# Q's back scan moved into the gather stage of a graph network kernel, begun from fetched Q rows

### Which function is being tuned?

```python
Q = _ln(h @ Wq[i], gq[i], bq[i])
K = _ln(h @ Wk[i], gk[i], bk[i])
qi = Q[src]
kj = K[dst]
score = (qi * kj).sum(-1) + 0.1 * (edge_attr * qi[:, :RBF]).sum(-1) + logm[dst]
smax = jax.ops.segment_max(score, src, num_segments=N)
es = jnp.exp(jnp.minimum(score - smax[src], 20.0))
denom = jax.ops.segment_sum(es, src, num_segments=N)
alpha = es / (denom[src] + 1e-10)
m = h[dst] @ Wm[i]
aggi = jax.ops.segment_sum(alpha[:, None] * m, src, num_segments=N)
```

### What was edited?

`qk_step` stores Q to memory as well. `edge_step` takes in the scan: at its start GpSimd fetches, for each partition, the Q row at the partition's first segment end. From these rows the carry between the partitions is formed, and each column's scan begins with its carry as initial value, so no repair follows. `segment_scan` with `back=True` is no longer called. The gathers land in six slots rather than two (four of them in `hz`), the loops of ScalarE and VectorE over the chunks are unrolled, and the load of the digits in layer 1 moves into `edge_step`. Where the first segment ends is found once, in `make_slots`. Core of the diff:

```diff
@@ make_slots
+ link(v.tensor_copy(scanf[:], pos_i[:]))
+ link(v.scalar_tensor_tensor(scanf[:], is_end[:], -65536.0, scanf[:], ALU.mult, ALU.add))
+ link(v.tensor_reduce(col[:, 0:1], scanf[:], AX.X, ALU.min))
+ link(v.tensor_scalar(col[:, 1:2], trail[:, 0:1], -65536.0, 65536.0, ALU.mult, ALU.add))
+ link(v.tensor_tensor(col[:, 0:1], col[:, 0:1], col[:, 1:2], ALU.add))
+ link(v.tensor_copy(first_end[:], col[:, 0:1]))
@@ new function
+ def scan_from_first_ends(v, s):
+     link = Chain(v, s["s_chain"])
+     rev = slice(None, None, -1)
+     v.wait_ge(s["s_first"], 16)
+     link(v.tensor_scalar(tmp[:, 1, 0:1], trail[:, 0:1], -1.0, 1.0, ALU.mult, ALU.add))
+     link(v.tensor_scalar(col[:, 0:H], bufC[:, 0, 0, :], tmp[:, 1, 0:1], None, ALU.mult))
+     link(v.tensor_copy(tmp[:, 0, 0:H], trail[:, 0:1].to_broadcast([P, H])))
+     v.sem_inc(s["s_dve"], 1)
+     v.wait_ge(s["s_pe"], 1)
+     link(v.tensor_copy(row[0:H, 0, :], ps[0][0:H, 0:P]))
+     link(v.tensor_copy(row[0:H, 1, :], ps[1][0:H, 0:P]))
+     link(v.memset(row[0:H, 2, :], 0.0))
+     link(v.tensor_tensor_scan(row[0:H, 2, 0:P - 1][:, rev], row[0:H, 1, 1:P][:, rev], row[0:H, 0, 1:P][:, rev], 0.0, ALU.mult, ALU.add))
+     v.sem_inc(s["s_dve"], 1)
+     v.wait_ge(s["s_pe"], 2)
+     link(v.tensor_copy(col[:, 0:H], ps[2][:, 0:H]))
+     v.sem_inc(s["s_dve"], 1)
+     for c in range(H):
+         g = G[:, rev, c]
+         v.tensor_tensor_scan(g, same_next[:, rev], g, col[:, c:c + 1], ALU.mult, ALU.add).then_inc(s["s_scan"], 1)
+     v.wait_ge(s["s_scan"], H)
@@ qk_step, SyncE
  sp.dma_start(tiles(d_kh)[:, bass.ds(n * CH, CH), 0:H], bufC[:, b % 2]).then_inc(st[b % 2], 16)
+ sp.dma_start(tiles(d_q)[:, bass.ds(n * CH, CH), :], G[:, bass.ds(n * CH, CH), 0:H]).then_inc(s["q_rows"], 16)
  if not last:
      load(n + RING, b)
...
+ sp.wait_ge(s["q_rows"], NCH * 16)
@@ edge_step
+ SLOTS = 6 if scored else 2
+ landing = [bufA[:, 0], bufA[:, 1], hz[:, 0], hz[:, 1], hz[:, 2], hz[:, 3]]
@@ edge_step, GpSimd
+ if scored:
+     pool.indirect_dma_start(bufC[:, 0, 0, :], None, d_q[:, :],
+                             bass.IndirectOffsetOnAxis(ap=first_end[:, 0:1], axis=0)).then_inc(s["s_first"], 16)
  for n in range(NCH):
-     b = n % 2
-     if n >= 2:
-         pool.wait_ge(s["e_cp"], n - 1 + START)
+     b = n % SLOTS
+     if n >= SLOTS:
+         pool.wait_ge(s["e_cp"], n - SLOTS + 1 + START)
@@ edge_step, VectorE
+ scan_from_first_ends(v, s)
+ if digits is not None:
+     pairs_digits(v, s, digits)
@@ the layers
- segment_scan(H, back=True, digits=1 if layer == 1 else None)
- edge_step(half=half)
+ edge_step(half=half, digits=1 if layer == 1 else None)
```

More of the change, by code:

```diff
@@ L135, in gnn_kernel @@
         d_h = d_kh[:, H:2 * H]
+        d_q = dram("q_rows", [NP, H])
         d_x1 = dram("x1_rows", [NP, H])
@@ L195, in gnn_kernel @@
         primer = sb("primer", [16, 4])
+        first_end = sb("first_end", [P, 1], I32)
         pair_i = dist_cw[:, :, :].rearrange("p a j -> p (a j)").bitcast(I32).rearrange("p (j a) -> p j a", a=2)
@@ L1514, in qk_step @@
         def qk_step(part=None):
-            s = phase(nc, ["q_ld0", "q_ld1", "q_ld2", "q_ld3", "q_st0", "q_st1", "q_tr", "q_mm", "q_sq", "q_var", "q_root", "q_chain", "q_achain", "o_sc"],
+            s = phase(nc, ["q_ld0", "q_ld1", "q_ld2", "q_ld3", "q_st0", "q_st1", "q_tr", "q_mm", "q_sq", "q_var", "q_root", "q_chain", "q_achain", "q_rows", "o_sc"],
                       ["q_done", "q_cp", "q_read"])
@@ L1643, in qk_step, with edge_step @@
             end_phase(nc, s)
-        def edge_step(table=None, half=None):
-            s = phase(nc, ["e_ld0", "e_ld1", "e_g0", "e_g1", "e_chain", *PAIR_SEMS], ["e_done", "e_cp"])
-            ld, g = [s["e_ld0"], s["e_ld1"]], [s["e_g0"], s["e_g1"]]
+        def edge_step(table=None, half=None, digits=None):
+            s = phase(nc, ["e_ld0", "e_ld1", "e_g0", "e_g1", "e_g2", "e_g3", "e_g4", "e_g5", "e_chain", "o_ld", "s_first", *PAIR_SEMS, *SCAN], ["e_done", "e_cp"])
             scored = table is None
+            SLOTS = 6 if scored else 2
+            ld, g = [s["e_ld0"], s["e_ld1"]], [s[f"e_g{n}"] for n in range(SLOTS)]
+            landing = [bufA[:, 0], bufA[:, 1], hz[:, 0], hz[:, 1], hz[:, 2], hz[:, 3]]
             with nc.Block() as block:
@@ L1654, in _ @@
                     def _(sp):
+                        if digits is not None:
+                            pairs_loads(sp, s, digits)
                         with sp.Fori(0, IT) as it:
@@ L1670, in _ @@
                             if scored:
-                                pool.indirect_dma_start(bufA[:, b, t, :], None, d_kh[:, :], far).then_inc(g[b], 16)
+                                pool.indirect_dma_start(landing[b][:, t, :], None, d_kh[:, :], far).then_inc(g[b], 16)
                             else:
@@ L1676, in _ @@
                 def _(act):
[L1677 to L1684, removed]
+                    for n in range(NCH):
+                        b = n % SLOTS
+                        act.wait_ge(g[b], (n // SLOTS + 1) * (16 * CH))
+                        if scored:
+                            act.wait_ge(s["e_done"], n + 1 + START)
+                        rows = landing[b][:, :, H:2 * H] if scored else bufC[:, b]
+                        act.copy(G[:, n * CH:(n + 1) * CH, 0:H], rows).then_inc(s["e_cp"], 1)
                 @block.vector
@@ L1691, in _, with scores @@
                         return
-                    def scores(at, b, landed, loaded):
-                        q_row, k_row = tmp[:, :, H:2 * H], bufA[:, b, :, 0:H]
+                    scan_from_first_ends(v, s)
+                    if digits is not None:
+                        pairs_digits(v, s, digits)
+                    def scores(at, b, slot, landed, loaded):
+                        q_row, k_row, k_part = tmp[:, :, H:2 * H], landing[slot][:, :, 0:H], landing[slot][:, :, 0:RBF]
                         link(v.tensor_tensor(q_row, G[:, at, 0:H], bcm(gb[:, 0, :]), ALU.mult))
                         link(v.tensor_tensor(q_row, q_row, bcm(gb[:, 2, :]), ALU.add))
-                        v.wait_ge(g[b], landed)
+                        v.wait_ge(g[slot], landed)
                         link(v.tensor_tensor(k_row, k_row, bcm(gb[:, 1, :]), ALU.mult))
@@ L1701, in scores @@
                         v.wait_ge(ld[b], loaded)
-                        link(v.scalar_tensor_tensor(bufA[:, b, :, 0:RBF], bufB[:, b, :, 0:RBF], 0.1, bufA[:, b, :, 0:RBF], ALU.mult, ALU.add))
+                        link(v.scalar_tensor_tensor(k_part, bufB[:, b, :, 0:RBF], 0.1, k_part, ALU.mult, ALU.add))
                         link(v.tensor_tensor(tmp[:, :, 0:H], k_row, q_row, ALU.mult))
@@ L1705, in scores @@
                         v.sem_inc(s["e_done"], 1)
[L1706 to L1714, removed]
-                    for n in range(NCH):
[L1716 to L1721, removed]
+                    if half is not None:
+                        pairs_one_hot(v, s, 0)
+                        pairs_one_hot(v, s, 1)
+                    for n in range(NCH):
+                        if half is not None:
+                            for t in range(n * CH, (n + 1) * CH):
+                                pairs_rank(v, s, t)
+                        scores(slice(n * CH, (n + 1) * CH), n % 2, n % SLOTS, (n // SLOTS + 1) * 16 * CH, n // 2 * 16 + 16)
+                    if half is not None:
+                        pairs_places(v, s, half)
+                if scored:
                     @block.tensor
                     def _(pe):
-                        pairs_products(pe, s, half)
+                        scan_carries(pe, s, H)
+                        if half is not None:
+                            pe.wait_ge(s["s_dve"], 3)
+                            pairs_products(pe, s, half)
             end_phase(nc, s)
```

### Where does the old version spend its time?

The page is one execution under the profiler, slowest core; times in us unless marked ns, Lnnn a source line. Parts: engine busy times, 40 slices in busy tenths (PEclk is TensorE's granted clock), DMA queues, the critical chain, the costliest instruction groups (busy, mean ns, idle before and its releaser), DMA issues. The chain is left out here.

```text
span 10405.3 us, 83397 instructions
## 1 busy us (share of the span) xinstructions
PE 3644.6 (35%) x18993; PEld 2866.0 (28%) x18993; DVE 5394.4 (52%) x14229; ACT 1601.6 (15%) x2816; POOL 5615.5 (54%) x5506
## 2 busy tenths in 40 slices
PE   7661774812343463434620066000700001420044
PEld 3551552502211452114620065000700001420044
DVE  8665554376777667786663486536822003100333
ACT  1440111312100231002310034000300000100011
POOL 1651777710276764767637500473077673767376
PEclk9785775555666566665655557555555555555555
DMA  1331224224221242212422124121331112221233
GB/s 49 106 107 51 78 80 67 51 36 81 58 52 37 39 74 58 51 36 41 76 53 51 36 54 92 36 52 25 72 64 44 17 20 62 60 40 20 59 67 71
DMA packets 1742964, 577.79 MB, mean 56 GB/s; under 512 B 1635222, under 2 KB 1675686, under 8 KB 1742246
## 3 DMA queue, kind: packets, MB, share of 16 engines
q1 hardware_dynamic: 1567014, 407.49, 18.2%
q0 software_dynamic: 175744, 168.14, 8.6%
HBM read 396.28 MB, written 178.90 MB: 55 GB/s over the span
## 5 line engine op out<-in xcount | busy, mean ns | idle before, releaser
L1671 POOL DMA_INDIRECT bufA<-k_h_rows,far_idx x1568 | 1617.2, 1031 | 2075.9 <-PEq L1651 815.8
L1310 POOL DMA_INDIRECT bufA<-scanned_rows,end_idx x784 | 757.0, 966 | 495.0 <-issue 248.7
L1496 PE MATMUL psw<-ident,hz 128*96 128x128 f32 x2352 | 527.8, 416 | 1167.2 <-DVEq L1354 1166.8
L1022 PE MATMUL psm<-ident,col 128*49 128x128 f32 (+2 forms) x12 | 5.2, 432 | 2352.6 <-DVEq L1001 2352.6
L1509 PEld LDWEIGHTS psm<-wz,xT 96*128 96x128 f32 x4704 | 803.7, 269 | 60.8 <-issue 60.1
L1509 PE MATMUL psm<-wz,xT 96*128 96x48 f32 x4704 | 811.9, 350 | 21.9 <-ACT xT L1455 20.9
L997 DVE TENSOR_TENSOR_SCAN G<-same_prev,G 128x392 f32 x343 | 297.7, 947 | 1006.2 <-PEq L110 1006.2
L1496 PEld LDWEIGHTS psw<-ident,hz 128*96 128x96 f32 x2352 | 445.7, 198 | 1202.9 <-issue 1182.4
L1022 PEld LDWEIGHTS psm<-ident,col 128*49 128x49 f32 (+2 forms) x12 | 1.7, 139 | 2354.4 <-DVEq L1001 2354.4
L851 POOL DMA_INDIRECT edges_by_src<-G,slot_i x392 | 381.9, 974 | 451.1 <-DVE slot_i L802 332.2
L1699 DVE TENSOR_TENSOR bufA<-bufA,gb 128x672 f32<-128x672 f32 x112 | 96.7, 864 | 923.5 <-DMA bufA<-k_h_rows,far_idx 923.5
(11 more groups left out here) (362 smaller groups left out, 11713.3 us busy)
## 6 DMA issues: line engine op xcount, KB each, us to landing
k_h_rows<-bufC SPq DMA_DIRECT2D x252, 336.0 KB
hz<-k_h_rows SPq DMA_DIRECT2D x224, 336.0 KB
bufD<-edges_by_src SPq DMA_DIRECT2D x140, 280.0 KB
hz<-low_digits_by_tile SPq DMA_DIRECT2D x28, 896.0 KB
hz<-keys_by_tile SPq DMA_DIRECT2D x28, 896.0 KB, 8.0
bufA<-k_h_rows,far_idx POOLq DMA_INDIRECT x1568
scanned_rows<-G SPq DMA_DIRECT2D x2, 9604.0 KB
hz<-slot_rows SPq DMA_DIRECT2D x56, 336.0 KB
```

The costliest lines, as they stand in the source:

```text
L1310: pool.indirect_dma_start(bufA[:, b, t, 0:HC], None, d_seg[:, :], bass.IndirectOffsetOnAxis(ap=end_idx[:, at:at + 1], axis=0)).then_inc(g[ ...
L1496: last = pe.transpose(psw[0:2 * H, q, (t % 4) * P:(t % 4 + 1) * P], hz[:, b, t, :], ident[:])
L1671: pool.indirect_dma_start(bufA[:, b, t, :], None, d_kh[:, :], far).then_inc(g[b], 16)
```

### How long did it take before?

| what | value |
|---|---|
| time, median of 3 runs | 10425.05 us (10417.58 to 10437.82) |
| the profiled execution: its own time, its span | 10406.97 us, 10405.3 us |
| granted TensorE clock, mean over the span | 0.595 |
| VectorE (DVE) busy | 5394.4 us, 52% of the span |
| GpSimd (POOL) busy | 5615.5 us, 54% of the span |
| `edge_step`, gathers from `k_h_rows`, all layers | 1568, mean 1031 ns |
| idle of VectorE before the first operation on gathered K rows | 923.5 us, over 112 chunks |
| layer 0's projection (2530 to 2692 us): waits of TensorE for loads of h | 34.9 us, 20 times |
| bytes moved by DMA | 577.79 MB |

### What was predicted before the run?

The scan stage was taken to hold the gathers back 87.2 us per layer, with gathers setting the pace behind it. Saving 87 - 12 - 4 - 20 = 51 us per layer, 204 over four, less 3, gave 10220 us, between 10120 and 10330.

### Faster or slower?

The edit saved 1.7% of the run time.

| | time, median | runs |
|---|---|---|
| before | 10424.33 us | 10417.58 to 10437.82, 4 runs |
| after | 10251.19 us | 10234.58 to 10255.74, 4 runs |

The ratio is 0.9829 with a 95% interval of 0.9812 to 0.9846: 173 us faster. The profiled execution of after took 10253.17 us, its span 10251.5 us.

A forecast was written before the change was run, and what follows sets the result against it.

The forecast's parts named there:

- Nearly all of the 87 us per layer between scan and gathers can go: Between projection and gathers: dropping the repair and starting gathers beside the scan removes nearly all of 87.2 us per layer.
- the 4 us that were set aside for fetching the Q rows and landing the last store: Before the gathers: one more transfer for the Q rows and the last Q store's landing cost about 4 us per layer.
- Gathers beside a scan are slower, 12 us per layer: In the gather stage: gathers slow down beside the scan, so 45 us of scanning costs about 12 us per layer.
- The repair stops GpSimd and its removal makes the overlap clean: In layer 0's other scan: beside the repair only 2 indirect transfers went in 40 us; the change drops that repair.
- The projection pays 20 us per layer for the Q store: In the projection: half as many packets again, the store ahead of the next load; estimated 20 us per layer.
- The rival that the prediction named, a queue saturated by 192-byte pieces: In the projection: Q's store lengthens each by 90 us, about 10500 us; slower by over 0.2% had chance 0.06.
- The sum: Over a layer's three stages: 87 - 12 - 4 - 20 = 51 us saved per layer, 204 us over four.

### Why was the prediction right?

The prediction was 10220 us, 204 us less; the kernel took 10251 us, 173 us less, inside the range of 10120 to 10330 us. The main cause of the measured outcome is that the gathers no longer wait for the scan: with the changed kernel's gathers made to wait for the last scan, the time was 10379.7 us, 128.5 us more than with the overlap. The two parts of the change can be set side by side (us; the kernel before has two landing slots, the three others six):

| | with the repair, no Q store | without the repair, with Q store |
|---|---|---|
| scan in front of the gathers | 10423.3 | 10379.7 |
| scan beside the gathers | 10271.9 | 10251.2 |

Down a column the overlap gives 151.4 and 128.5 us; along a row, dropping the repair at the price of the Q store gives 43.6 and 20.7 us. Most of the gain is the overlap's in either case; the 20.7 us are no more than the runs of one kernel scatter. Dropping the repair gives so little only because the Q store takes most of it back: with the scan beside the gathers, the kernel without repair took 10142.5 us when the Q store was left out (its carries then come from rows of K, with the same work) and 10156.9 us when it stood behind the next load, 129 and 115 us under the kernel with the repair.

**Nearly all of the 87 us per layer between scan and gathers can go: right.** The stretch from the projection's last reduction to the first gather fell by 82.2 to 84.3 us in the four layers. That is the 87 us less the 4 us that were set aside for fetching the Q rows and landing the last store. Six landing slots were enough: no idle time between two gathers in these stages passed 0.5 us. Fewer slots were not tried.

**Gathers beside a scan are slower, 12 us per layer: right in kind, a little small.** 24 gathers went beside the scan at about 1.85 us each rather than 1.25, which is 14 us. Against the kernel whose gathers wait for the scan, the overlap made the stretch from first to last gather 12.8, 14.1, 14.4 and 14.6 us longer, much the same in every layer. Against the kernel before it grew by 8.6, 10.0, 16.4 and 19.5 us, 13.6 on average. That layers 2 and 3 lost some 9 us more than layers 0 and 1 is therefore for the most part not the scan's doing: with the gathers held back they lost 6 to 9 us more too. What does it is not settled.

**The repair stops GpSimd and its removal makes the overlap clean: right.** With the repair put beside the gathers, one indirect transfer lasted 37.33 us, against 0.94 us right behind. The Trainium skill, page "SBUF — State Buffer", section "SBUF: two separate sides", says that a VectorE operation with two SBUF inputs and a GpSimd operation that reads SBUF exclude each other for a whole instruction. For the repair the trace agrees, and goes further: 37.33 us are some 44 operations of 0.84 us each, so GpSimd was shut out over a whole train of them. Beside the scan, which also has two SBUF inputs, a transfer took 1.55 us against 0.95 us, so there GpSimd is slowed but not shut out for long. What makes the two differ was not tried.

**The projection pays 20 us per layer for the Q store: right for the store; a part that goes with TensorE's clock was missing.** The stage grew by 23.6 to 27.3 us, 25.5 on average and 102 us in all. With the store left out the four projections were 83 us shorter, 20.7 us per layer (16 to 21 us in the three layers where the granted clock was alike, within 0.01), and the whole kernel took 10142.5 us, 109 us less. The other 19 us, 4.8 per layer, stayed without the store. They go with a lower granted clock of TensorE: projections without a Q store took 151.9 to 154.3 us at 0.83 to 0.85 and 159.4 to 164.0 us at 0.75 to 0.80. Why the clock was lower is open. With the store kept but issued behind the next load the kernel took 10156.9 us, 94 us less than the kernel after. So most of the price was set, as the prediction argued, by the store standing ahead of the load that TensorE waits for. The rival that the prediction named, a queue saturated by 192-byte pieces, does not hold: with the load in front nearly as many packets went through layer 0's projection in 16 us less, at 92.2% of the engines against 77.6%. The Trainium skill, page "DMA: Bandwidth & Descriptors", section "Two DMAs through the same engine are not ordered", says that descriptors of one queue start in order on an engine; the 94 us that a swap of two issues brought back agree with it.

**The sum.** Per layer 87 - 4 - 13.6 - 25.5 - 2 = 42 us, where 51 were forecast. Of the 9 us missing, 5.5 are the projection (4.8 of them stay without the Q store), 1.6 the gathers, and 2 lie between the last gather and the softmax, for which the sum had no term; all four variants showed these 2 us as well. These misses are small and go one way, so none hid another.

### What carries over to other kernels?

When stages follow one another behind barriers, look at which engine sets the pace of the later stage and what it stands still for: starting that engine 83 us earlier in each layer was worth 128.5 us here. Dropping 40 us of VectorE work in each layer, work that also stopped that engine, was worth nearly as much (129 us), and all but 21 us of it went for an added store in another stage. An added store belongs behind the load that the loop waits for, even when the queue seems to have room; the same transfers in another order were worth 94 us. Before putting VectorE work beside indirect transfers, look for a place in the trace where the two already run together.

### What did the runs show of the hardware?

- The same 48 scans took 41.65 us with a constant as initial value and 44.55 us with a column of a tile as initial value (0.87 and 0.93 us each). It is not the gathers' doing: with the gathers held back they took 44.54 us, and the scans with the constant took 41.65 us beside gathers.
- Two VectorE operations of the same size, both reading two tiles, treat GpSimd very differently: 24 transfers in 41 us beside scans, 3 in 40 us beside scalar-tensor-tensor operations.
- The share that the DMA engines are busy did not tell which order was better: 77.6% in the slower one, 92.2% in the faster one, for nearly as many packets. The packets' own time was nearly the same, 135 us (77.6% of 174) and 142 us (92.2% of 154); most of the rise is the shorter stretch.
- The same projection, with no Q store, took 154.3 us at a granted clock of 0.83 and 159.6 us at 0.76, in two kernels that are alike up to its end.
